# Edge messages of a graph layer: the projected row is added to weight times row by the gather itself

**Trace summary.** How to read it: one execution, slowest core, us unless ns; L and a number is a source line. 1 busy time by engine, 2 the same in 40 slices (tenths; PEclk the granted TensorE clock), 3 DMA queues, 4 the chain that set the end, 5 groups by cost and what they waited for, 6 DMA issues and landing times.

```text
span 1017.6 us, 17092 instructions
## 1 busy us (share of the span) xinstructions
PE 938.3 (92%) x4664; PEld 485.1 (48%) x4664; DVE 636.5 (63%) x2222; ACT 854.7 (84%) x1363; POOL 746.5 (73%) x803
## 2 busy tenths in 40 slices
PE   7638989999999999999999999999999999990786
PEld 6636445544444444444444444444444444440554
DVE  7647983575466656736766576368565864458575
ACT  6528998899999999999999999999999999975122
POOL 6776777777777777777777777777777777773674
PEclk9758999999999999999999999999999999995799
DMA  7613343343344434433434344334343434343233
GB/s 257 197 54 109 125 148 101 107 148 114 98 133 122 129 106 137 135 97 114 147 117 125 105 147 123 108 117 145 106 126 115 147 117 124 105 137 122 63 104 98
DMA packets 65077, 125.32 MB, mean 123 GB/s; under 512 B 17728, under 2 KB 18880, under 8 KB 64976
## 3 DMA queue, kind: packets, MB, share of 16 engines
q1 hardware_dynamic: 39424, 72.55, 19.8%
q0 software_dynamic: 25120, 51.50, 19.4%
q10 hardware_dynamic: 432, 0.15, 0.1%
HBM read 63.18 MB, written 60.95 MB: 122 GB/s over the span
## 4 chain that ended last, share of the span: by engine, by line
PE 81%; DVE 9%; POOL 3%; ACT 2%; issue 2%; DMA 2%; DVEq 0%; POOLq 0%; SPq 0%
PE ps L1133 71%; POOL gath L434 3%; DVE ps L824 2%; PE ps L1029 2%; PE ps L1094 2%; PE ps L1092 2%; DVE runm L834 2%; ACT hots L563 1%; PE ps L1068 1%; PE ps L1105 1%; DMA gath<-m_tab,last_i 1%; DVE stats L609 1%; PE ps L1056 1%; DVE pieces L711 1%; DVE pieces L639 1%
## 5 line engine op out<-in xcount | busy, mean ns | idle before, releaser
L416 POOL DMA_INDIRECT gath<-q_tab,src_idx x704 | 666.0, 946 | 218.2 <-issue 186.9
L563 ACT ACTIVATE hots<-src_b,hot_bias 128x512 fp8e4<-128x512 int32 x1176 | 764.2, 720 | 42.1 <-PE ps L1133 41.9
L1133 PE MATMUL ps<-hots,pieces 128*128 128x512 fp8e4 x3528 | 776.0, 379 | 0.0
L1133 PEld LDWEIGHTS ps<-hots,pieces 128*128 128x128 bf16 x3528 | 341.5, 98 | 399.5 <-ACT hots L563 0.9
L834 DVE SCALAR_TENSOR_TENSOR runm<-runm,keep,ps 128x128 f32<-128x128 f32 x832 | 283.6, 341 | 18.9
L824 DVE SCALAR_TENSOR_TENSOR ps<-ps,w_sb,gath 128x128 f32<-128x128 f32 x704 | 233.8, 354 | 28.9 <-issue 24.4
L824 DVE SCALAR_TENSOR_TENSOR ps<-ww_b,w_sb,ps 128x128 f32<-128x128 f32 x128 | 42.0, 351 | 269.1 <-PE ps L1105 262.8
L434 POOL DMA_INDIRECT gath<-m_tab,last_i x49 | 47.4, 967 | 30.2 <-DMA m_tab<-runm 15.5
L808 DVE TENSOR_SCALAR_CACHE_REDUCE aggT<-ps,node_k 128x832 bf16<-128x832 f32 x51 | 55.0, 1079 | 0.0
L584 ACT COPY aggT<-ps 128x512 f32<-128x512 f32 (+1 forms) x13 | 7.3, 561 | 40.2 <-PE ps L1174 40.2
L393 POOL DMA_INDIRECT gath<-in_x_dram,src_idx x32 | 31.1, 973 | 11.4 <-issue 9.2
(11 more groups left out here) (122 smaller groups left out, 460.5 us busy)
## 6 DMA issues: line engine op xcount, KB each, us to landing
m_tab<-runm SPq DMA_DIRECT2D x208, 256.0 KB, 2.4
gath<-q_tab,src_idx POOLq DMA_INDIRECT x704, 2.5
src_b<-in_src_pe_dram SPq DMA_DIRECT2D x24, 256.0 KB, 4.3
xs<-in_x_dram SPq DMA_DIRECT2D x7, 448.0 KB, 8.0
q_tab<-pieces SPq DMA_DIRECT2D x7, 448.0 KB, 2.7
out_dram<-xs SPq DMA_DIRECT2D x12, 256.0 KB, 2.1
gath<-m_tab,last_i POOLq DMA_INDIRECT x49, 2.5
gath<-in_x_dram,src_idx POOLq DMA_INDIRECT x32, 4.2
```

What stands on the lines that cost most here:

```text
L416: pool.indirect_dma_start(gath_2[i % 2][:, s, j, :], None, q_tab, bass.IndirectOffsetOnAxis(src_idx[:, col:col + 1], 0)).then_inc(last_gat ...
L563: nc.scalar.activation(hots[:, n % RING, :], src_b[:, i % 2, :], ACT.Abs_reciprocal_sqrt, bias=hot_bias[:, t:t + 1], scale=STEEP, saturate ...
L1133: last = nc.tensor.matmul(ps_acc[i % 2], pieces[:, k, t, :], hots[:, n % RING, :], start=t == 0 and k == 0, stop=t == NT - 1 and k == PIEC ...
```

**Timings so far.**

| what | before |
|---|---|
| median of the runs | 1018.62 us |
| profiled execution, own time | 1019.45 us |
| profiled execution, span | 1017.6 us |
| mean granted TensorE clock | 0.961 |
| TensorE busy | 938.3 us (92%) |
| ScalarE busy | 854.7 us (84%) |
| GpSimd busy | 746.5 us (73%) |
| VectorE busy | 636.5 us (63%) |
| gathers from `q_tab` | 704, 2.5 us from issue to landing |

**Reference program.**

```
h = relu(layernorm(x))                                  # x: 6250 x 128, float32
msgs = h[dst] @ Wd + h[src] @ Ws + ew[:, None] * ww + bm    # 106250 edges, sorted by dst
agg = segment_max(msgs, dst)                            # 0 where a node has no edge
out = x + relu(h @ W1a + agg @ W1b + b1) @ W2 + b2
```

**Change tried.** VectorE writes weight times `ww` into the gather buffer (`fill_slot`), four operations a slot, and raises `filled`. The gather waits for it and adds the projected row to what it finds there (`compute_op=ALU.add`). `maximum` then reads the gather buffer itself. Slot `PS` and the first loop stay as they were. The slots of loop i + 2 are filled right after `maximum` of the same slot in loop i; those of loop 1 are filled ahead of the first loop's edge work.

```
+FILL_NO = {(i, s): n for n, (i, s) in enumerate((i, s) for i in range(1, LOOPS) for s in range(SLOTS) if s != PS)}
...
                     if s == PS:
                         pool.wait_ge(qe_made, PE_LOOPS)
+                    else:
+                        pool.wait_ge(filled, FILL_NO[i, s] + 1)
                     for j in range(G):
...
                         pool.indirect_dma_start(gath_2[i % 2][:, s, j, :], None, q_tab,
-                                                bass.IndirectOffsetOnAxis(src_idx[:, col:col + 1], 0)
+                                                bass.IndirectOffsetOnAxis(src_idx[:, col:col + 1], 0),
+                                                compute_op=ALU.bypass if s == PS else ALU.add
...
+            def fill_slot(i, s, odd):
+                for j in range(G):
+                    one = nc.vector.tensor_scalar(gath_2[odd][:, s, j, :], ww_b[:, :],
+                                                  w_sb[:, bass.ds(i * PER_LOOP + s * G + j, 1)], None, ALU.mult)
+                one.then_inc(filled, 1)
...
-                        dve.wait_ge(edge_step, base + (2 * j + 1))
+                        dve.wait_ge(edge_step, base + (2 * j if summed else 2 * j + 1))
...
-                            in1=ps_msg[:, (s * G + j) % MSGS, :], op0=ALU.min, op1=ALU.max).then_inc(edge_step, 1)
+                            in1=gath_2[odd][:, s, j, :] if summed else ps_msg[:, (s * G + j) % MSGS, :],
+                            op0=ALU.min, op1=ALU.max).then_inc(edge_step, 2 if summed else 1)
...
+                    if summed:
+                        for j in range(G):
+                            maximum(j)
+                    else:
+                        (message and maximum as before)
+                    if s != PS and fill:
+                        dve.wait_ge(edge_step, base + OPS)
+                        fill_slot(i + 2, s, odd)
...
+            for s in range(SLOTS):
+                if s != PS:
+                    fill_slot(1, s, 1)
             edge_loop(0, 0, n=0)
```

More of the change, by code:

```diff
@@ L250, in build @@
         edge_step = sem("edge_step")
+        filled = sem("filled")
         gathered = [[sem(f"gathered{b}_{i}") for i in range(SLOTS)] for b in range(2)]
@@ L815, in add_b2, with edge_loop @@
                                         ALU.add).then_inc(b2_added, 1)
-            def edge_loop(i, odd, n=None, last=False, count=None, mark=False):
+            def fill_slot(i, s, odd):
[3 more added lines that the diff above has]
+                one.then_inc(filled, 1)
+            def edge_loop(i, odd, n=None, last=False, count=None, mark=False, fill=True):
                 for s in range(SLOTS):
@@ L821, in edge_loop @@
                     sums_in_psum = n == 0 or by_pe
+                    summed = n != 0 and s != PS
                     def message(j):
@@ L847, in edge_loop @@
                             dve.wait_ge(last_gathered[j], 16)
-                            message(j)
                             maximum(j)
@@ L859, in edge_loop @@
                         dve.wait_ge(gathered[odd][s], 16 * G * ((i + 1) // 2 if odd else i // 2))
[L860 to L864, removed]
+                    if summed:
+                        for j in range(G):
+                            maximum(j)
+                    else:
+                        message(0)
+                        for j in range(1, G):
+                            message(j)
+                            maximum(j - 1)
+                        maximum(G - 1)
+                    if s != PS and fill:
+                        dve.wait_ge(edge_step, base + OPS)
+                        fill_slot(i + 2, s, odd)
                     if s in (2, 4, 6):
@@ L908, in _ @@
             edge_loop(COUNT_TO + 2, 1)
-            edge_loop(COUNT_TO + 3, 0)
+            edge_loop(COUNT_TO + 3, 0, fill=False)
             dve.wait_ge(sel_summed, 1)
@@ L913, in _ @@
             nc.vector.tensor_copy(cmask_T[:, :], ps_cmask).then_inc(carry_step, 1)
-            edge_loop(LOOPS - 1, 1, last=True)
+            edge_loop(LOOPS - 1, 1, last=True, fill=False)
             def onehots(g, slot, n):
```

**Effect.** The edit cost 44.5% of the run time.

| what | before | after |
|---|---|---|
| median of the runs | 1018.62 us | 1472.99 us |
| profiled execution, span | 1017.6 us | 1470.9 us |
| GpSimd busy | 746.5 us (73%) | 1175.1 us (80%) |
| TensorE busy | 938.3 us (92%) | 993.9 us (68%) |
| VectorE busy | 636.5 us (63%) | 667.8 us (45%) |

The change makes the kernel slower by a factor of 1.445 (95% interval 1.442 to 1.449). The predicted time was 1043 us, the range 1038 to 1180.

The account below looks back on a forecast made before the run. TensorE and VectorE together end the edge stage, GpSimd nearly as tight. First gather at about 83 us, last at about 962, VectorE's end at 965.5 instead of 941.9: 1018.6 + 24 = 1043 us, range 1038 to 1180.

Parts of the forecast that it names:

- What bounds the kernel: End of the edge stage: TensorE until about 919 us and VectorE until 942 us set it, GpSimd's gathers nearly as tight.
- GpSimd's own time for a gather that adds: GpSimd's 704 gathers: possible extra time, 70 us for every 0.1 us, less than even odds, stretching the range upwards only.
- The late first gather: Start of GpSimd's gathers: waiting for a loop 1 fill moves it from 45.7 to about 83 us, the tail some 24 us.
- Nothing gives this back: GpSimd's gathers after the late start: 703 steps of 1.25 us put the last start at about 962 us, nothing regained.
- the forecast's end at one maximum after the landing: After the last gather start: landing of 2.5 us and one maximum of 0.34 us, VectorE ending at about 965.5 us.
- Later fills cost nothing: Fills after the first: they come well ahead of GpSimd and cost nothing.
- The operation moved off VectorE's path behind the gather: VectorE behind the gather: one 0.35 us operation a column less brings little, at most some ten us of backlog.

**Why the prediction was wrong.**

**The main cause.** An indirect gather that adds to its destination holds GpSimd 1.555 us, a plain one 0.946 us; the 0.30 us gap behind each stays. There are 704 gathers (700 of them adding), and GpSimd issued them nearly without a stop before, level with TensorE. So the extra time goes into the span almost whole: the stretch from the first to the last gather grew from 882.9 to 1307.6 us, which is 424.7 of the 453.3 us. With the addition alone taken out of the changed kernel it took 1047.9 us; with the addition alone put into the kernel before, that took 1413.1 us.

**What bounds the kernel** was read rightly: TensorE ends its last one-hot slot at about 919 us and GpSimd starts its last gather at 928.6 us, so GpSimd has only its early start to spare. In the profile after, GpSimd and its gaps are 88% of the chain.

**The step that failed** is the term "GpSimd's own time for a gather that adds". The prediction set its extra to zero in the likeliest case, gave an extra "less than even odds", and cut the range at 1180 us, which leaves room for 0.2 us a gather. Measured were 0.61 us. It had worked out that each 0.1 us is worth 70 us. By that price 0.61 us on each of 700 gathers are 427 us, and 425 us were measured, so the price was right and the size put into it was wrong. No row of the kernel before held such an operation, and at 70 us for each 0.1 us on the engine that has no slack, a range that ends at 0.2 us claimed knowledge that was not there.

The Trainium skill's page "Collectives: The Full Stack", section "The bandwidth ceiling: the fold count and why AG ≠ RS ≠ AR", says that the add of a ReduceScatter needs two source reads and takes two read descriptors a chunk, where the copy of an AllGather takes one. Carried over to a gather, that speaks for an extra of some size. The traces agree only in direction: the queue fed by GpSimd carried 103520 packets instead of 25120, that is 112 more for each of the 700 adding gathers (144 against 32), for the same 51.50 MB. And the time does not follow the rows alone: with 64 rows an adding gather still took 1.42 us, with 32 rows 1.33 us, and with half the bytes a row the same 1.55 us. Which part of GpSimd's work makes the fixed part, some 0.40 us by an estimate from these times, stays open.

**The late first gather** was forecast at about 83 us, because the first fills stand behind other work in VectorE's order, and it came at 83.8 us. The forecast gave this term 24 us. With the addition left out of the gathers, where it can be seen alone, the kernel took 1047.9 us, which is 29 us more than the kernel before. There the first gather starts 36.8 us later, the stretch to the last gather is 1.8 us longer, and VectorE is done 3.3 us after the last start instead of 13.3 us. Most of the missing 5 us is the forecast's own rounding: it took 1.25 us a gather, but 882.9 us over 703 steps are 1.256 us, and that is 4 us. (It also wrote 965.5 us where its terms, 962 + 2.5 + 0.34, give 964.8 us.) With the fills of the first loop moved up into idle gaps of VectorE the same kernel took 1017.6 us, so the late fill is the cause of this term.

**"Nothing gives this back"** held for GpSimd, which never made up for its late start. Behind the last gather 9.5 us do come back in the changed kernel (VectorE ends 3.8 us after the last start instead of 13.3 us), and the forecast's end at one maximum after the landing had that in it.

**"Later fills cost nothing"** held for the waits: after the first one GpSimd's gaps stay at 0.30 us. Some gathers beside the fills and the new maxima are longer, by 5.4 us in sum in the kernel with the addition left out (671.4 against 666.0 us busy).

**The operation moved off VectorE's path behind the gather** brings little, as forecast: with the addition left out and the first fills moved up, the kernel is at 0.998 of the time before (0.997 to 0.999).

**What to carry to other kernels.**

Before work is moved into a transfer, ask which engine builds that transfer and how much slack it has. Here one operation of 0.35 us a column left the path of an engine with idle time, on which a fill took its place (VectorE was busy for 636.5 us before and 667.8 us after), and 0.61 us a gather were put on the engine that had no slack. Where the forecast hangs on the time of an operation that no row shows, on the busiest path and hundreds of times over, give it a price for each 0.1 us and a range as wide as the ignorance, and measure that one operation first. And when a first load gets a new producer, look where that producer stands in its engine's order: its place moved the first gather by 38 us, and moving it up, in the kernel with plain gathers, brought the first gather back to 45.8 us.

**What the runs showed of the hardware that was not expected.**

Time of one indirect gather on GpSimd (each followed by the same 0.30 us gap), from a kernel in which each slot had its own form of gather:

| gather | plain | adding |
|---|---|---|
| 128 rows of 512 bytes | 0.94 us | 1.55 us |
| 128 rows of 256 bytes | 0.94 us | 1.55 us |
| 64 rows of 512 bytes | 0.90 us | 1.42 us |
| 32 rows of 512 bytes | not run | 1.33 us |

So halving the bytes of a row changed nothing on GpSimd, and rows are cheap (0.0006 us each plain, about 0.002 us each adding). By an estimate from these times the addition costs some 0.4 us before any row is counted.

The packets become more and smaller: 144 instead of 32 for the same 64 KB. In the kernel with the seven forms the queue carried 53920 packets, which is exactly what comes out if each adding gather takes one packet a row and 16 more (144, 144, 80 and 48) and each plain one 32, whatever its form. So the packets fall with the rows, while most of the extra time does not.

The landing is later too, 3.3 us after the gather's start instead of 2.5 us (medians of the changed kernel and the one before). The first 1.55 and 0.95 us of that are the gather's time on GpSimd, so 0.6 of the 0.8 us are the longer hold on GpSimd. In the Trainium skill's page "DMA: Bandwidth & Descriptors", section "Anatomy of one DMA — SWDGE (gpsimd) path", descriptor generation is a "small, variable" part of about 2 us a DMA. The landing of 2.5 us is near those 2 us, but 0.95 of it is time on GpSimd and not a small part, if that time is descriptor generation. For a stream of gathers it sets the pace, since the landings overlap and GpSimd's own time does not.
